# The last sweep of a two-layer gated graph network: gates of two rows together, closing sums on GpSimd, one join moved

**Profile.** The page is one execution under the profiler, slowest core; times in us unless marked ns, Lnnn a source line. Parts: engine busy times, 40 slices in busy tenths (PEclk is TensorE's granted clock), DMA queues, the critical chain, the costliest instruction groups (busy, mean ns, idle before and its releaser), DMA issues.

```text
span 933.8 us, 14521 instructions
## 1 busy us (share of the span) xinstructions
PE 907.4 (97%) x5948; PEld 412.9 (44%) x5948; DVE 603.2 (65%) x930; ACT 109.3 (12%) x239; POOL 238.3 (26%) x310
## 2 busy tenths in 40 slices
PE   4899999999999999999999999999999999999996
PEld 1233334343444444445463544546455464553332
DVE  6212324255364757577695868779687798886887
ACT  2220100101001010000001010010100101002553
POOL 2201002032031414132242314324143252441100
PEclk9999999999999999999999999999999999999999
DMA  9999999999999999999999999999999999999993
GB/s 360 420 421 420 421 421 420 421 420 420 421 419 422 403 423 412 421 389 407 409 393 420 368 424 381 414 415 371 423 380 401 413 387 394 340 399 421 396 373 124
DMA packets 53347, 371.44 MB, mean 398 GB/s; under 512 B 5920, under 2 KB 8096, under 8 KB 8480
## 3 DMA queue, kind: packets, MB, share of 16 engines
q1 hardware_dynamic: 53280, 370.50, 97.4%
HBM read 368.38 MB, written 2.10 MB: 397 GB/s over the span
## 4 chain that ended last, share of the span: by engine, by line
PE 88%; DMA 9%; DVE 1%; issue 0%; ACT 0%; SPq 0%; DVEq 0%
PE low L428 34%; PE late L398 25%; PE up L398 19%; DMA ring<-adj_tiles 9%; PE late L452 5%; PE hr_ps L478 1%; PE hr_ps L475 1%; PE iz_ps L475 1%; PE up L475 1%; PE hr_ps L496 1%; PE up L478 0%; DVE acc L675 0%; DVE ring L688 0%; DVE sums L691 0%; DVE sums L752 0%
## 5 line engine op out<-in xcount | busy, mean ns | idle before, releaser
L398 PE MATMUL up<-ring,y 128*64 128x512 f32 x728 | 169.4, 601 | 17.3 <-DMA ring<-adj_tiles 17.2
L398 PE MATMUL late<-ring,y 128*64 128x512 f32 x728 | 168.1, 596 | 0.8 <-DVE acc L675 0.8
L675 DVE TENSOR_TENSOR acc<-late,acc 128x512 f32<-128x512 f32 x137 | 94.2, 687 | 104.6 <-PE late L398 55.5
L428 PE MATMUL low<-ring,terms 128*64 128x256 f32 x848 | 154.6, 379 | 0.0
L686 DVE TENSOR_TENSOR sums<-ring 128x512 f32<-128x512 f32 x106 | 110.5, 1042 | 46.3 <-DMA ring<-adj_tiles 25.1
L357 POOL TENSOR_TENSOR terms<-y 128x256 f32<-128x256 f32 x106 | 91.2, 860 | 189.0 <-PE low L428 187.9
L428 PE MATMUL low<-sums,y 128*64 128x256 f32 x848 | 109.5, 379 | 0.0
L428 PE MATMUL low<-ring,y 128*64 128x256 f32 x848 | 109.5, 379 | 0.0
L428 PEld LDWEIGHTS low<-ring,terms 128*64 128x64 f32 x848 | 88.5, 137 | 46.0
L428 PE MATMUL low<-sums,terms 128*64 128x256 f32 x424 | 108.8, 379 | 0.0
L398 PEld LDWEIGHTS up<-ring,y 128*64 128x64 f32 x728 | 50.5, 138 | 112.1 <-issue 104.1
(11 more groups left out here) (122 smaller groups left out, 651.0 us busy)
## 6 DMA issues: line engine op xcount, KB each, us to landing
ring<-adj_tiles SPq DMA_DIRECT2D x302, 1024.0 KB, 12.1
hold<-adj_tiles SPq DMA_DIRECT2D x45, 1024.0 KB, 12.1
hold<-x_feat SPq DMA_DIRECT2D x2, 1024.0 KB, 11.9
out_feat<-hold SPq DMA_DIRECT2D x16, 128.0 KB, 5.4
hs<-x_tok SPq DMA_DIRECT2D x1, 1024.0 KB, 11.3
hs<-x_tok SPq DMA_DIRECT2D x1, 512.0 KB, 4.4
hs<-x_tok SPq DMA_DIRECT2D x1, 384.0 KB, 17.2
cst<-consts SPq DMA_DIRECT2D x1, 326.0 KB, 13.3
```

Of the source, the lines that this page charges most:

```text
L398: last = pe.matmul(acc[half, :], st[:, c, cols], tile[:, c, :], start=first and c < 2, stop=True, skip_group_check=True)
L428: return pe.matmul(low[bank][half, part], st, moving, start=first, stop=True, skip_group_check=True)
L675: dve.tensor_tensor(acc2[:, row, :], late[g % 2][:, :], acc2[:, row, :], ALU.add).then_inc(late_added, 1)
```

**Starting point.**

| | before |
|---|---|
| median of 3 runs (lowest to highest) | 936.07 us (934.95 to 936.86) |
| the profiled execution's own time | 935.6 us |
| its span in the profile | 933.8 us |
| TensorE busy | 907.4 us, 97% |
| VectorE busy | 603.2 us, 65% |
| GpSimd busy | 238.3 us, 26% |
| ScalarE busy | 109.3 us, 12% |
| mean traffic with HBM | 398 GB/s |
| TensorE on the chain that ended last | 88% |
| DMA on that chain | 9% |

**Reference program.**

```python
h = relu(layernorm(x))                 # x is 8192 x 64, adj is 8192 x 8192, all fp32
def ggc(h, adj, W, wih, whh, bih, bhh):
    m = adj @ (h @ W)                  # the adjacency product, the bulk of the work
    i_r, i_z, i_n = split(m @ wih.T + bih, 3)
    h_r, h_z, h_n = split(h @ whh.T + bhh, 3)
    r, z = sigmoid(i_r + h_r), sigmoid(i_z + h_z)
    n = tanh(i_n + r * h_n)
    return (1 - z) * n + z * h
h = relu(ggc(h, adj, layer 1 weights))
out = x + relu(ggc(h, adj, layer 2 weights))
```

**Change tried.** The rows of the last sweep come in another order (the one-tile rows 14, 13, 12 each one or two places earlier). For ten rows the gates are made two rows at a time: on TensorE the reset and update products of both, then the candidate parts of both; on ScalarE the sigmoids of both, then both tanh. VectorE's order follows. The closing sum of the blend, `mix + n_gate`, is made by GpSimd for all rows of the sweep but the last; before it was so for two rows. In step 16 VectorE joins row 15's layer-2 sums before the third tile's work and not before the first's.

```diff
--- before.py
+++ after.py
@@ -54,8 +54,11 @@
         AGAIN.append(later[at:at + n])
         at += n
     assert at == len(later)
-    LAST = [(15, []), (6, [14]), (7, [14]), (14, []), (8, [14]), (9, [14]), (13, []), (0, [14]), (10, [14]), (12, []),
+    LAST = [(15, []), (6, [14]), (14, []), (7, [14]), (13, []), (8, [14]), (12, []), (9, [14]), (0, [14]), (10, [14]),
             (1, [14]), (11, [14]), (2, [14]), (3, [14]), (4, [14]), (5, [14])]
+
+
+    GATES_WITH = [[], [0]] + [[k - 2, k - 1] if k % 2 else [] for k in range(2, NB - 4)] + [[NB - 5], [NB - 4], [NB - 3], [NB - 2]]
 
 
     CATS = 3
@@ -362,6 +365,11 @@
                 pool.wait_ge(mix_ready, t + 1)
                 pool.tensor_scalar(hs[:, t, :], mix[0], 0.0, None, ALU.max).then_inc(hs_kept, 1)
 
+            def close_mix(q):
+                k = gate_set(q)
+                pool.wait_ge(z_applied, q + 1)
+                pool.tensor_tensor(mix[k], mix[k], n_gate[k], ALU.add).then_inc(mix_summed, 1)
+
             pool.memset(eps[:, :], EPS).then_inc(eps_set, 1)
             pool.memset(acc2[:, 0, :], 0.0).then_inc(zeroed, 1)
             for k, (b0, b1) in enumerate(PIECES):
@@ -385,10 +393,9 @@
             for k, (row, before) in enumerate(LAST):
                 cat_state(NB + k, row)
 
-            for q in (2 * NB - 3, 2 * NB - 2):
-                k = gate_set(q)
-                pool.wait_ge(z_applied, q + 1)
-                pool.tensor_tensor(mix[k], mix[k], n_gate[k], ALU.add).then_inc(mix_summed, 1)
+                for m in GATES_WITH[k - 1] if k >= 1 else []:
+                    close_mix(NB + m)
+            close_mix(2 * NB - 2)
 
         @block.tensor
         def _(pe):
@@ -461,7 +468,7 @@
                     tile = tile_of(2, row, j) if j - row >= HOLD else hold[:, hold_slot(row, j)]
                     halves(late[g % 2], y[:, j], Y2, tile, first=j == cols[0]).then_inc(tile_done, 1)
 
-            def gate_products(layer, q):
+            def reset_and_update(layer, q):
                 pe.wait_ge(cat_lo, q + 1)
                 pe.wait_ge(cat_hi, q + 1)
                 pe.wait_ge(cat_m, q + 1)
@@ -474,12 +481,19 @@
                     for h, half in enumerate((LO, HI)):
                         pe.matmul(bank[half, S_PART], cst[:, w[layer]], src[:, h * HB:(h + 1) * HB], start=True,
                                   stop=True, skip_group_check=True)
+
+            def candidate_parts(layer, q):
+                src, k = cat_of(q), gate_set(q)
                 for h, half in enumerate((LO, HI)):
                     pe.matmul(hr[k][half, N_PART], cst[LO, WN[layer]], src[LO, h * HB:(h + 1) * HB], start=True,
                               stop=True, skip_group_check=True)
                     last = pe.matmul(iz[k][half, N_PART], cst[HI, WN[layer]], src[HI, h * HB:(h + 1) * HB], start=True,
                                      stop=True, skip_group_check=True)
                 last.then_inc(n_done, 1)
+
+            def gate_products(layer, q):
+                reset_and_update(layer, q)
+                candidate_parts(layer, q)
 
             def turn_h0(i):
                 b = ORDER[i]
@@ -552,8 +566,10 @@
             pe.wait_ge(h1_kept, NB)
             for k, (row, before) in enumerate(LAST):
                 late_products(row, before + [NB - 1])
-                if k >= 1:
-                    gate_products(1, NB + k - 1)
+                for m in GATES_WITH[k]:
+                    reset_and_update(1, NB + m)
+                for m in GATES_WITH[k]:
+                    candidate_parts(1, NB + m)
             gate_products(1, 2 * NB - 1)
 
         @block.scalar
@@ -631,9 +647,10 @@
                 act.wait_ge(late_added, group[row, (before + [NB - 1])[0]] + 1)
                 act.wait_ge(cat_m, NB + k)
                 act.activation(m_up[HI, :], acc2[LO, row, :], ACT.Copy).then_inc(up_moved, 1)
-                if k >= 1:
-                    sigmoids(1, NB + k - 1)
-                    tanh(1, NB + k - 1)
+                for m in GATES_WITH[k]:
+                    sigmoids(1, NB + m)
+                for m in GATES_WITH[k]:
+                    tanh(1, NB + m)
 
                 if k == 10:
                     act.activation(left_m[HI, :], acc2[LO, LAST[-1][0], :], ACT.Copy).then_inc(tail_moved, 1)
@@ -803,9 +820,12 @@
             for t in range(NB + 1):
                 if t >= 1:
                     messages(t - 1)
-                if t >= 2:
+                if 2 <= t < NB:
                     join_second(t - 1)
                 for n, (kind, i, j) in enumerate(TURN[t]):
+
+                    if t == NB and n == GATES_AT:
+                        join_second(t - 1)
                     first_layer(n, t)
                     place = SUMS_AT[t][n]
                     if n == DUE_AT and t < NB:
@@ -824,8 +844,8 @@
             def second_layer_out(q, row):
                 k = gate_set(q)
                 res = resid[row // 8][:, row % 8, :]
-                if 2 * NB - 3 <= q <= 2 * NB - 2:
-                    dve.wait_ge(mix_summed, q - 2 * NB + 4)
+                if q < 2 * NB - 1:
+                    dve.wait_ge(mix_summed, q - NB + 1)
                 else:
                     step(dve.tensor_tensor(mix[k], mix[k], n_gate[k], ALU.add))
                 dve.wait_ge(resid_in[row // 8], 16)
@@ -837,15 +857,21 @@
             for k, (row, before) in enumerate(LAST[:-1]):
                 q = NB + k
                 add_late(row, before + [NB - 1])
-                if k >= 2:
-                    blend(q - 2, LAST[k - 2][0])
+
+                gated = GATES_WITH[k - 1] if k >= 1 else []
+                for m in GATES_WITH[k - 2][1:] if k >= 2 else []:
+                    second_layer_out(NB + m, LAST[m][0])
+                for m in gated[:1]:
+                    blend(NB + m, LAST[m][0])
                 dve.wait_ge(n_done, cat_freed(q))
                 dve.wait_ge(up_moved, q + 1)
                 dve.tensor_tensor(cat_of(q)[HI, :], acc2[HI, row, :], m_up[HI, :], ALU.add).then_inc(cat_m, 1)
-                if k >= 2:
-                    second_layer_out(q - 2, LAST[k - 2][0])
-                if k >= 1:
-                    candidate(1, q - 1)
+                for m in gated[:1]:
+                    second_layer_out(NB + m, LAST[m][0])
+                for m in gated[1:]:
+                    blend(NB + m, LAST[m][0])
+                for m in GATES_WITH[k]:
+                    candidate(1, NB + m)
                 if k == 11:
                     dve.wait_ge(tail_moved, 1)
                     step(dve.tensor_tensor(left_m[HI, :], acc2[HI, LAST[-1][0], :], left_m[HI, :], ALU.add))
```

**After the run.** Run time stayed within half a per cent, down by 0.19%.

| | before | changed |
|---|---|---|
| median of 14 runs each (lowest to highest) | 935.6 us (934.73 to 936.86) | 933.9 us (932.82 to 934.9) |
| ratio, 95% interval | 1 | 0.9981 (0.9974 to 0.9988) |
| the profiled execution's own time | 935.6 us | 934.4 us |
| its span | 933.8 us | 932.6 us |

A forecast was written before the change was run, and what follows sets the result against it. The prediction took TensorE to bound the last sweep: 936.07 - 0.84 (the wait) - 0.75 (the pairs) = 934.5 us, 8 times in 10 within 933.4 to 936.3.

The forecast's parts named there:

- TensorE sets the pace there: Last sweep: TensorE busy without a gap that matters from 850 us to the last product; only its own stream counts.
- The wait of 0.84 us for VectorE's addition goes: Start of step 16: moving the join puts two additions about 1.5 us earlier, removing TensorE's wait, minus 0.84 us.
- A pair of rows made together saves 0.15 us: Last sweep's gates: five pairs each save one crossing to quadrants and back, minus 0.75 us, at most 1.3.
- GpSimd's sums neither help nor cost: Last sweep: closing sums take 0.4 us a row from VectorE but slow it beside them; neither counted.
- The tail is the same: Behind the last tile: the same in both kernels, so nothing was counted.
- The strongest way to the other side: Five pairs: VectorE delivers the second row's message late, TensorE waits 0.5 us each, 937.7 us; no separate chance given.

**Why the prediction was right, and where its terms were off.**

The prediction was 934.5 us, 1.6 below the kernel before; the chip gave 933.9 us against 935.6, a gain of 1.7 us (1.1 to 2.4). The main cause is that TensorE, which sets the pace of the whole last sweep, needed 2.34 us less from the first tile of step 16 to the last row's gates: 85.85 us before, 83.51 after. Of these, 1.56 us come from going five times fewer from matmuls over 128 rows to quadrants of 64 rows and back, and 0.92 us from a wait for VectorE that went; 0.13 us were lost at the end.

- **TensorE sets the pace there, and what leaves its stream leaves the time.** Right, as far as single traces and medians with intervals of 0.8 us to either side can tell. With VectorE's join of row 15 alone moved, TensorE's stretch fell by 0.92 us and the median by 0.93; with the pairs and GpSimd's sums but the join in its old place it fell by 1.44 and the median by 1.49; with the join moved and the pairs' candidate parts kept apart it fell by 0.78 and the median by 0.74. For the whole change (2.34 and 1.7) and for the change with the sums back on VectorE (2.47 and 2.14) the median fell by less than the stretch; both differences lie within the intervals, and so the closeness of the other three is partly luck.
- **The wait of 0.84 us for VectorE's addition goes, and none comes in its place.** Right: VectorE now empties the banks before it joins row 15's sums, and the transpose that follows doesn't wait either. The addition came 1.1 us ahead of TensorE, and not 1.5 as foreseen. With the join alone moved the stretch fell by 0.92 us. What this is over 0.84 us is overlap: idle time is counted from the end of the matmul before, and without the wait the next one starts 0.07 us ahead of that end (at 845.23 in the changed kernel, where the last quadrant matmul runs from 844.92 to 845.30).
- **A pair of rows made together saves 0.15 us, at most 0.26, since TensorE goes once and not twice from matmuls over 128 rows to quadrants of 64 rows and back (a crossing).** The mechanism was right and its size was not: 0.75 us in the sum stood for 1.56 measured. The prediction took part of the quadrants' extra time for their own weight loads, which would stay, and it took the crossing to end at the next tile's start. With only the candidate parts of each pair put apart again, the stretch grew from 83.51 to 85.07 us: 1.56 us over five pairs, 0.31 us each. The trace shows where it lies. The last reset or update group before the quadrants takes 0.53 us instead of 0.43; the first quadrant group 0.27 instead of the 0.21 of the later ones in a pair; the last one 0.32 instead of 0.22; and the tiles that follow 3.49 us for two instead of 3.43. That is 0.10 + 0.06 + 0.10 + 0.06 us, 0.32 from these rounded starts against 0.31 from the whole stretch. In a pair the later quadrant groups run at 0.21 to 0.22 us, so what looked like the quadrants' own cost was the crossing's. The Trainium skill, page "TensorEngine Tiling (Array Packing)", section Tiling Modes, says under Key Properties that changing the tiling mode drains TensorE while changing only the tile does not. The trace agrees: the price falls at 128 to 64 rows and back, and not between two rows' candidate parts in different banks.
- **GpSimd's sums neither help nor cost.** Right in the sweep, wrong at the end. VectorE's busy time fell by 3.9 us (603.2 to 599.3), but it waited 0.62 us for a sum in each of six rows, 3.7 us in all. In just these six the sum ran beside VectorE's message and took 1.23 to 1.27 us; in the rows where it took 0.72 or 0.73 VectorE had no such wait. With the sums back on VectorE no wait of TensorE came up, so the relief was not needed.
- **The tail is the same.** Missed by a little. In the last rows VectorE's wait for a sum delays the tanh and the last message; TensorE idles 0.12 us longer, and from the last reset products to the last instruction it takes 6.30 us where it took 6.19. With the sums back on VectorE both were gone, the idle time at 0.29 us again and the rest at 6.20.
- **The strongest way to the other side, TensorE waiting 0.5 us at each pair for the second row's message.** It didn't come: TensorE showed no wait in the paired rows, with or without GpSimd's sums.

In all 0.92 + 1.56 - 0.13 - 0.10 = 2.25 us by the traces, against 0.84 + 0.75 = 1.59 in the prediction. The medians gave 1.7, within 0.1 us of the forecast gain, and with a term at half its size that closeness is luck. Their interval holds both sums, so the chip's time alone could not have told that the pairs' term was too small. The traces and the run with the parts apart do.

**What to carry to other kernels.**

Where TensorE sets the pace, look at the distance between the starts of its groups, not at their lengths. Where it widens as the height of the matmuls changes, there is a price for each change (here 0.31 us there and back), and putting those of one height together saves it; count it on all four sides, the groups before, at the start, at the end and behind. To test a change of order inside a longer rewrite, put back that order alone and keep everything else. And when two executions differ by a microsecond ahead of the part that was changed, measure a stretch that begins behind it. A sum handed to an idle engine still costs a wait where the next step needs it soon and it runs beside an addition that slows it: 0.62 us in six rows here. In the middle that was hidden behind TensorE; at the end 0.23 us of it reached the time of the trace.

**What the hardware showed that I had not expected.**

A change from matmuls of 128 rows to quadrants of 64 and back cost TensorE 0.31 us, of which 0.06 us fell into the group behind the return; between the candidate parts of two rows, in other banks, it cost nothing (0.21 us from group to group).

When GpSimd's addition and VectorE's addition of two operands in SBUF ran together, the one that began second took longer. GpSimd's sum took 1.23 us when it began 0.05 us behind VectorE's message (918.41 behind 918.36), which kept its 0.69 us. Where GpSimd's sum had begun first it kept its 0.72 us, and VectorE's message took 0.98 instead of 0.69:

```profile
870.97 0.72 POOL L371 TENSOR_TENSOR sums<-sums 128x256 f32<-128x256 f32 x1 [3.42 <-DVE sums L769]
...
871.26 0.98 DVE L868 TENSOR_TENSOR cat_pair<-acc,m_up 64x512 f32<-64x512 f32 x1 [0.38 <-ACT m_up L649]
...
873.53 0.69 DVE L692 TENSOR_TENSOR acc<-late,acc 128x512 f32<-128x512 f32 x1
873.58 0.73 POOL L371 TENSOR_TENSOR mix_first<-mix_first,n_first 128x256 f32<-128x256 f32 x1 [1.88 <-DVE mix_first L769]
```

Beside VectorE's addition from a PSUM bank (L692) neither took longer: 0.69 and 0.73 us. The Trainium skill, page "VectorE: DVE Perf Modes", section "Two Vector instructions with no wait between them", has VectorE read its second SBUF operand through an interface that it shares with GpSimd; these rows agree, since an addition took longer only where VectorE had two operands in SBUF.
